# Own tokens as 32 of every 128, causal blocks of 1280 columns, squares added by GpSimd, and FFN1 group sums in strips

**Trace summary.** The page is one execution under the profiler, slowest core; times in us unless marked ns, Lnnn a source line. Parts: engine busy times, 40 slices in busy tenths (PEclk is TensorE's granted clock), DMA queues, the critical chain, the costliest instruction groups (busy, mean ns, idle before and its releaser), DMA issues.

```text
span 2707.8 us, 37113 instructions; the slowest of 8 cores (2696.3 to 2707.8 us)
## 1 busy us (share of the span) xinstructions
PE 2403.5 (89%) x13112; PEld 1107.2 (41%) x13376; DVE 1700.3 (63%) x1968; ACT 1595.5 (59%) x1143; POOL 156.6 (6%) x300
## 2 busy tenths in 40 slices
PE   1999997677777776967999999999999999999999
PEld 1555442122222222423555555555555554444444
DVE  3677354988877842347666666666666665566664
ACT  2555214589999993424656565655656556556462
POOL 0000000000000000000000000000000001000000
PEclk9999998799999998987999999999999999999999
DMA  7444342233444414942444444444434347565650
GB/s 179 144 157 145 62 74 44 47 59 67 70 70 71 77 18 85 222 121 41 69 63 70 64 70 64 65 69 65 68 63 70 64 70 133 106 122 107 115 112 31
DMA packets 62820, 231.08 MB, mean 85 GB/s; under 512 B 7600, under 2 KB 7856, under 8 KB 58544
## 3 DMA queue, kind: packets, MB, share of 16 engines
q0 software_dynamic: 42624, 155.21, 36.3%
q1 hardware_dynamic: 20016, 73.48, 8.0%
HBM read 367.08 MB, written 16.78 MB: 142 GB/s over the span
## 4 chain that ended last, share of the span: by engine, by line
PE 73%; issue 9%; ACT 8%; DVE 6%; DMA 3%; DVEq 0%; ACTq 0%; another core or an unknown queue 0%; POOLq 0%; SPq 0%
PE pq L1043 26%; PE pq L1064 16%; ACT p4b L687 6%; PE pf4t L1043 6%; PE psS L946 4%; PE pq L437 4%; PE pq L570 4%; PE pq L803 3%; PE pf5t L459 2%; PE pf4t L459 2%; DVE part L735 2%; DVE rc_sb L707 2%; DMA xt<-x_all 2%; DMA wob<-wo 1%; PE pf7t L667 1%
## 5 line engine op out<-in xcount | busy, mean ns | idle before, releaser
L1043 PE MATMUL pq<-ln2x,slots 128*128 128x512 bf16 x3183 | 850.4, 382 | 34.5 <-DVE ln2x L888 29.3
L935 ACT ACTIVATE ab<-slots 128x2048 bf16<-128x2048 bf16 x192 | 365.7, 1905 | 207.5 <-DVE slots L997 168.9
L1043 PEld LDWEIGHTS pq<-ln2x,slots 128*128 128x128 bf16 x3280 | 317.4, 98 | 403.7 <-issue 44.9
L1064 PE MATMUL pq<-hn,slots 128*128 128x512 bf16 x2007 | 440.2, 379 | 3.1 <-DVE hn L1137 1.0
L937 ACT ACTIVATE slots<-slots 128x2048 bf16<-128x2048 bf16 x192 | 366.8, 1910 | 17.6
L678 ACT ACTIVATE u<-pq 128x2048 f32<-128x2048 f32 x144 | 270.4, 1878 | 60.5 <-PE pq L626 48.9
L1043 PE MATMUL pf4t<-ln2x,slots 128*128 128x512 bf16 x792 | 300.2, 379 | 1.3
L1064 PEld LDWEIGHTS pq<-hn,slots 128*128 128x128 bf16 x2048 | 200.3, 98 | 242.8 <-issue 1.4
L687 ACT ACTIVATE p4b<-u 128x2048 bf16<-128x2048 f32 x144 | 273.8, 1902 | 0.0
L620 PE MATMUL pq<-qfm,kfm 128*128 128x512 bf16 x558 | 149.7, 387 | 134.6 <-ACT u L678 131.0
L997 DVE TENSOR_TENSOR slots<-ab,slots 128x2048 bf16<-128x2048 bf16 x192 | 235.4, 1226 | 33.9 <-DVE ab L994 33.9
(11 more groups left out here) (105 smaller groups left out, 2168.0 us busy)
## 6 DMA issues: line engine op xcount, KB each, us to landing
slots<-w POOLq DMA_DIRECT2D x192, 512.0 KB, 6.1
xt<-x_all SPq DMA_DIRECT2D x32, 1024.0 KB, 5.3
aw<-w POOLq DMA_DIRECT2D x64, 512.0 KB, 6.2
wqh<-wq POOLq DMA_DIRECT2D x16, 512.0 KB, 5.5
xt_own<-xt_own SPq DMA_DIRECT2D x16, 512.0 KB, 10.1
wob<-wo POOLq DMA_DIRECT2D x16, 512.0 KB, 8.6
x1s<-x SPq DMA_DIRECT2D x16, 512.0 KB, 8.4
x1l<-x1s SPq DMA_DIRECT2D x16, 512.0 KB, 7.4
```

The costliest lines, as they stand in the source:

```text
L935: a.activation(out=ab, in_=w, func=AF.Abs).then_inc(s["q_abs"], 1)
L1043: mm = pe.matmul(self.f1_bank[r % 5], w[:, dc * 128:(dc + 1) * 128], ln2x[:, dc * OWN + tc * 512:dc * OWN + tc * 512 + 512], start=(dc == ...
L1064: mm = pe.matmul(self.f2_bank[2 * (d % 2) + tc], w[:, k * 128:(k + 1) * 128], hn[:, hc * OWN + tc * 512:hc * OWN + tc * 512 + 512], start= ...
```

**Starting point.**

| | before |
|---|---|
| time, median of 3 | 2708.04 us (2706.53 to 2927.92) |
| the profiled execution | 2709.35 us, span 2707.8 us |
| PE / DVE / ACT / POOL busy | 89% / 63% / 59% / 6% |
| tanh (L678), exp (L687), 144 each | 1878 ns and 1902 ns each |
| PE and ACT busy, 650 to 950 us (attention) | 220.2 and 291.6 us of 300 |
| PE and ACT busy, 1250 to 1500 us (FFN1) | 248.4 and 148.4 us of 250 |

**Computes.**

```python
x = x + attn(layernorm(x))     # 16 heads, 4 key groups, width 128, rope
#   scores = 30*tanh(((q @ k.T) + alibi) / sqrt(128) / 30), causal, softmax, @ v, @ Wo + bo
x = x + ffn(layernorm(x))
#   gate, up = split(x @ ternary(w_gate_up).T)      # w_gate_up: 16384 x 2048
#   h = silu(gate) * up;  hn = rms_norm(h)
#   out = hn @ ternary(w_proj).T                    # w_proj: 2048 x 8192
# ternary: groups of 64 weights; scale = mean|w|, w -> clip(round(w/scale), -1, 1)*scale
```

**Patch.** Each core's own tokens are now 32 of every tile of 128 (`128t + 32*lane` and on), so the queries of one k come from four tiles. In the own block, key tile i is met by the queries of tiles i to 3 alone: 512, 384, 256 and 128 columns, together 1280, and only 32 x 32 corners are masked per head, with one small mask. The own block becomes the second of its group for k > 0. The copies of transposed tiles into `q_in` are made for each tile, a quarter as wide. In FFN1 the group sums are made in two steps: four matmuls of 512 columns into strips of 32 partitions (`bd32`), a VectorE reduction over four to 128 columns, and one float32 matmul of 128 columns that adds the strips. The squares go to GpSimd, half an item pair at a time, into a float32 accumulator that TensorE sums once at the end. The first four items use a shorter form of the strips.

```diff
-def own_qtiles(cfg, lane):
-    d = derived(cfg)
-    return [lane + 4 * k for k in range(d["NSLOT"])]
-def qcols(cfg, lane, qc):
-    d = derived(cfg)
-    slots = (range(0, d["NA_SLOTS"]) if qc == 0
-             else range(d["NA_SLOTS"], d["NSLOT"]))
-    cols = []
-    for k in slots:
-        t = lane + 4 * k
-        cols.extend(range(t * 128, t * 128 + 128))
-    return np.array(cols, dtype=np.int64)
+def own_tokens(cfg, lane):
+    return np.concatenate([np.arange(32) + 128 * t + 32 * lane for t in range(cfg["T"] // 128)])
...
-    bd4 = np.kron(np.eye(32), np.ones((4, 4))).astype(BF)
+    bd32 = np.kron(np.eye(32), np.ones((4, 1))).astype(BF)
+    bd4 = np.tile(np.kron(np.eye(32), np.ones((1, 4))), (4, 1)).astype(np.float32)
...
+        rest = np.array([i for i in range(128) if i // 32 != lane])
+        inside = np.concatenate([np.arange(32) + 32 * lane, rest])
+        order = np.concatenate([128 * t + inside for t in range(T // 128)])
...
+            mask=(inside[:, None] <= 32 * lane + np.arange(32)[None, :]).astype(BF), sel=sel,
...
+                a.copy(out=self.q_in_tile(u)[:, 0:8, :], in_=src[:, :, 0:32]).then_inc(s["qi_ev"], 1)
...
+            order = [k - 1, k] + list(range(k - 2, -1, -1)) if k else [0]
             for g in range(4):
-                for b in range(k, -1, -1):
-                    yield k, g, b, b == k, b == 0, n, 4 * k + g
+                for j, b in enumerate(order):
+                    yield k, g, b, j == 0, j == k, n, 4 * k + g
                     n += 1
+    OWN_PS = [512, 128, 1024, 1280]
+    OWN_P = [384, 0, 896, 1152]
...
+    def wide(self, i):
+        return 128 - 32 * i
...
+            else:
+                def keys(i):
+                    at, w = self.OWN_PS[i], 4 * self.wide(i)
+                    pe.matmul(self.pq4[:, at:at + w],
+                              sb["kfm"][:, g * 4096 + (4 * b + i) * 128:g * 4096 + (4 * b + i + 1) * 128],
+                              q.rearrange("p (h n) -> p h n", n=128)[:, :, 32 * i:], start=True, stop=False)
+                def position(i):
+                    at, w = self.OWN_PS[i], 4 * self.wide(i)
+                    r = slice(32 * min(i, 2), 32 * min(i, 2) + 9)
+                    c0 = 1024 if i == 3 else 0
+                    return pe.matmul(self.pq4[:, at:at + w], sb["alk_sb"][r, c0:c0 + 128],
+                                     sb["alm_sb"][r, g * 512:(g + 1) * 512].rearrange(
+                                         "p (h n) -> p h n", n=128)[:, :, 32 * i:], start=False, stop=True)
+                for i in range(3):
+                    keys(i)
+                for i in range(3):
+                    position(i)
+                keys(3)
+                mm = position(3)
             mm.then_inc(s["qk"], 1)
...
         pe.wait_ge(s["exp"], n + 1)
-        if first:
+        if first and hg:
+            pe.wait_ge(s["ctx_cp"], hg)
+            pe.wait_ge(s["den_cp"], hg)
+        p = sb[f"p4b{n % 3}"]
+        v = lambda i: sb["vtm"][:, (4 * b + i) * 512 + g * 128:(4 * b + i) * 512 + g * 128 + 128]
+        if b < k:
+            for i in range(4):
+                pe.matmul(self.ctx_bank, v(i), p[:, i * 512:(i + 1) * 512],
+                          start=(first and i == 0), stop=(last and i == 3))
+            for i in range(4):
+                mm = pe.matmul(self.den_bank[32 * i:32 * i + 32, :], sb["ones_sb"][:, 0:32],
+                               p[:, i * 512:(i + 1) * 512], start=first, stop=last, skip_group_check=True)
+        else:
             pe.wait_ge(s["mask"], hg + 1)
-            if hg:
-                pe.wait_ge(s["ctx_cp"], hg)
-                pe.wait_ge(s["den_cp"], hg)
-        p = sb[f"p4b{n % 3}"]
-        for i in range(4):
-            t = 4 * b + i
-            pe.matmul(self.ctx_bank, sb["vtm"][:, t * 512 + g * 128:t * 512 + g * 128 + 128],
-                      p[:, i * 512:(i + 1) * 512], start=(first and i == 0), stop=(last and i == 3))
-        for i in range(4):
-            mm = pe.matmul(self.den_bank[32 * i:32 * i + 32, :], sb["ones_sb"][:, 0:32],
-                           p[:, i * 512:(i + 1) * 512], start=first, stop=last, skip_group_check=True)
+            for i in range(4):
+                at, w = self.OWN_P[i], 4 * self.wide(i)
+                pe.matmul(self.ctx_bank.rearrange("p (h n) -> p h n", n=128)[:, :, 32 * i:], v(i),
+                          p[:, at:at + w], start=(first and i == 0), stop=(last and i == 3))
+            for i in range(4):
+                at, w = self.OWN_P[i], 4 * self.wide(i)
+                strip = i if k else 0
+                mm = pe.matmul(self.den_bank[32 * strip:32 * strip + 32, :].rearrange(
+                                   "p (h n) -> p h n", n=128)[:, :, 32 * i:], sb["ones_sb"][:, 0:32],
+                               p[:, at:at + w], start=(first and i == 0), stop=last, skip_group_check=True)
         mm.then_inc(s["pv"], 1)
...
+        rows = slice(0, 128) if hg >= 4 else slice(0, 32)
+        pe.matmul(self.bc_bank, sb["sel_sb"][rows, :], sb["den_sb"][rows, :],
+                  start=True, stop=True).then_inc(s["den_bc"], 1)
...
+            src = self.pq4[:, 128:1408] if own[n] else self.pq4[:]
+            a.activation(out=sb[f"u4{n % 2}"][:, 0:1280 if own[n] else 2048], in_=src, func=AF.Tanh,
+                         scale=CS).then_inc(s["tanh"], 1)
...
+            w = 1280 if own[n] else 2048
+            a.activation(out=sb[f"p4b{n % 3}"][:, 0:w], in_=sb[f"u4{n % 2}"][:, 0:w], func=AF.Exp,
                          scale=SOFTCAP).then_inc(s["exp"], 1)
...
+            if k and b == k:
+                self.dve_mask(v, n, hg)
             if last:
                 v.wait_ge(s["pv"], n + 1)
                 if hg:
                 if hg:
                     v.wait_ge(s["ctx"], hg)
                 v.tensor_copy(out=sb["ctx_sb"][:], in_=self.ctx_bank).then_inc(s["ctx_cp"], 1)
-                if hg + 1 < 32:
+                if hg < 3:
...
-        m = (sb["mask_sb"][:].rearrange("p (t q) -> p t q", q=128).unsqueeze(2)
-             .broadcast_to([128, 4, 4, 128]))
+        m = sb["mask_sb"][:, 0:32].unsqueeze(1).broadcast_to([128, 4, 32])
         v.wait_ge(s["exp"], n + 1)
-        v.tensor_tensor(p, p, m, ALU.mult).then_inc(s["mask"], 1)
+        for i in range(4):
+            at, w = self.OWN_P[i], self.wide(i)
+            p = sb[f"p4b{n % 3}"][:, at:at + 4 * w].rearrange("p (h q) -> p h q", h=4)[:, :, 0:32]
+            mm = v.tensor_tensor(p, p, m, ALU.mult)
+        mm.then_inc(s["mask"], 1)
...
-    def pe_group_sum(self, pe, m):
+    def pe_group_parts(self, pe, m):
 
         s, sb = self.s, self.sb
         pe.wait_ge(s["q_abs"], m + 1)
         if m:
+            pe.wait_ge(s["q_cp"], m)
+        if m and m < 4:
             pe.wait_ge(s["q_sc"], m)
-        for k in range(16):
-            mm = pe.matmul(self.psS[:, (m % 2) * 128:(m % 2) * 128 + 128], sb["bd4_sb"][:],
-                           sb[f"ab{m % 2}"][:, k * 128:(k + 1) * 128], start=(k == 0), stop=(k == 15))
-        mm.then_inc(s["q_ps"], 1)
+        if m < 4:
+            for j in range(4):
+                for i in range(4):
+                    mm = pe.matmul(self.psS[32 * i:32 * i + 32, 256:384], sb["bd32_sb"][:],
+                                   sb[f"ab{m % 2}"][:, (4 * i + j) * 128:(4 * i + j + 1) * 128],
+                                   start=(j == 0), stop=(j == 3), skip_group_check=True)
+            mm.then_inc(s["q_pp"], 1)
+            return
+        for i in range(4):
+            mm = pe.matmul(self.part_bank[32 * i:32 * i + 32, :], sb["bd32_sb"][:],
+                           sb[f"ab{m % 2}"][:, i * 512:(i + 1) * 512],
+                           start=True, stop=True, skip_group_check=True)
+        mm.then_inc(s["q_pp"], 1)
+    def dve_parts(self, v, m):
+        s, sb = self.s, self.sb
+        v.wait_ge(s["q_pp"], m + 1)
+        if m:
+            v.wait_ge(s["q_th"], m)
+        if m < 4:
+            v.tensor_copy(out=sb["t32"][:].bitcast(F32), in_=self.psS[:, 256:384]).then_inc(s["q_cp"], 1)
+            return
+        v.reduce_sum(sb["t32"][:].bitcast(F32).unsqueeze(2), self.part_bank.rearrange("p (k n) -> p n k", n=128),
+                     axis=AX.X).then_inc(s["q_cp"], 1)
+    def pe_group_sum(self, pe, m):
+        s, sb = self.s, self.sb
+        pe.wait_ge(s["q_cp"], m + 1)
+        if m:
+            pe.wait_ge(s["q_sc"], m)
+        pe.matmul(self.psS[:, (m % 2) * 128:(m % 2) * 128 + 128], sb["bd4_sb"][:],
+                  sb["t32"][:].bitcast(F32), start=True, stop=True).then_inc(s["q_ps"], 1)
...
+            if m % 2 == 0 and m - 8 < self.n1:
+                self.pool_square(g, (m - 8) // 2)
...
+                if dc == 8 and 4 <= m + 3 < n1 and m >= 1:
+                    self.pe_group_sum(pe, m + 3)
...
-            if m % 2 == 1 and m >= 3:
-                self.pe_rms_sum(pe, m // 2 - 1)
             if m + 4 < n1:
-                self.pe_group_sum(pe, m + 4)
```

(143 more changed lines are left out.)

25 lines of the change are left out of this document (9 added, 16 removed).

**Outcome.** Run time went up by 3.8%.

| | before | after |
|---|---|---|
| median | 2708.31 us (2706.53 to 2927.92) | 2880.45 us (2810.44 to 3090.28) |
| the profiled execution, its span | 2709.35 us, 2707.8 us | 2813.1 us, 2811.6 us |
| ratio of the times | | 1.0381, 95% interval 1.0358 to 1.0405 |
| first to last reciprocal (attention) | 574.4 us | 707.2 us |
| first to last matmul of FFN1 | 1056.2 us | 1029.0 us |

The kernel became 3.8% slower.

What follows compares the result with a forecast made beforehand. The prediction took ScalarE to set attention's pace and gapless TensorE to bound FFN1. It summed 2708 - 45 (FFN1) + 65 (attention) = 2728 us and took 2722 us, range 2670 to 2770.

Steps and rivals of the forecast that it cites:

- forecast as +65 us: Attention: +63 us for 18 groups, +8 for k = 1 and 2, -6 for the rest, together +65 us.
- TensorE would stand about 6 us for it: Attention, second block of a group: TensorE arrives at 876.82, mask ends near 882.7; some 1.6 us hidden behind ScalarE.
- about 3.5 us lost per group: Attention: net loss per group from the mask wait, after the part hidden behind ScalarE and part of its 1.3 us saving.
- The 18 groups priced at 63 us: Attention, from k = 3 to the middle of k = 7: about 3.5 us lost per group, +63 us.
- +8 us together: Attention, groups of k = 1 and 2: a loss of 8 us in all.
- The remaining groups, given -6 us: Attention, groups outside k = 1, 2 and the 18 from k = 3 to mid k = 7: 6 us saved.
- ScalarE's saving of 41 us: Attention, own blocks: 0.65 us less per activation, 1.3 us per head group, 41 us if nothing else waits.
- FFN1, forecast as -45 us: FFN1, TensorE's stream: about 22 us from group sums and 27 us from rms matmuls, ScalarE giving back a few; -45 us.
- 0.15 to 0.2 us were forecast: FFN1, group sums on TensorE: each item gives back this much, times 124, about 22 us.
- The "few us": FFN1: ScalarE's square now waits for GpSimd and may give a few us back.
- the smaller copies into `q_in`: Copies into `q_in`: said to be off TensorE's path, with no time priced.
- The strongest way to the other side: Whole kernel: mask wait mostly in three probability buffers' slack, attention keeps 30 of 41 us, FFN1 gives 50; 2630 us.

**Why the prediction was wrong.**

The forecast was no change clear of 2% (2722 us, between 2670 and 2770); the kernel took 2811 us. The direction in both stages was right, and the terms of both had the wrong size.

**The main cause, forecast as +65 us, measured as +132.8 us.** The change makes the masked own block the second of its head group, and so puts its mask in VectorE's order behind the reciprocal (3.36 us), the normalization (0.69 us) and a weight reduction (3.6 us). The prediction said that TensorE would stand about 6 us for it; it stood 6.05 us at one boundary and 163.7 us in all 28 waits. This is the cause of the measured slowdown: with the own block first again and all the rest of the change kept, the kernel took 2666.6 us, 1.5% less than before, and attention's reciprocals spanned 562.5 instead of 707.2 us. The kernel before with nothing but the own block second took 2879.3 us. And with only the weight reductions moved behind the mask it took 2722.8 us.

**The step that failed: "about 3.5 us lost per group".** It priced the wait, but took TensorE's matmuls behind it at full speed. Behind the wait they run at 1.2 GHz: four score matmuls in 1.89 us instead of 1.02 at one boundary, and ScalarE waits for just these. Behind each of the 26 waits of 3.9 us or more the own block's four matmuls took 0.9 to 1.2 us, against 0.7 us behind the two waits of 2.5 us. The groups of k = 3 to 6 became 5.3 to 6.1 us longer. The 18 groups priced at 63 us lost about 100. With twenty unused matmuls in the wait the granted clock stayed at 0.98, and the groups of k = 3 to 6 were 3.5 to 4.2 us longer than before, near the forecast; attention was 40.1 us shorter than without them. So of the 132.8 us the clock is about 40; the other 93 or so are the wait at full clock, less what the packing saved.

**k = 1 and 2 were undersized.** They were given +8 us together and lost 4 x (3.8 + 3.7) = 30 us. With k = 1 the own block is also the group's last, so the next reciprocal waits for TensorE's products behind the mask: of one such interval of 14.4 us VectorE worked 9.6 us and waited 4.8 us for TensorE, which ran at the half clock. With twenty unused matmuls in the wait these groups were 2.0 and 2.6 us longer than before, not 3.8 and 3.7. That the longer chain explains the part that stays was not tried. The remaining groups, given -6 us, lost 3: the saving in ScalarE's operations did not show there.

**ScalarE's saving of 41 us was overrated as such.** The activations of an own block did become shorter (1.24 and 1.26 us instead of 1.88 and 1.90), but with the own block first, where no mask is waited for, they bought only 574.4 - 562.5 = 12 us of attention: ScalarE's waits for scores were 71.7 us in that kernel and 45.3 us before, which takes back 26. With the own block second, the packing was worth 747.4 - 707.2 = 40 us; that holds also the smaller mask (0.64 instead of 1.23 us) and the own block's narrower matmuls at the half clock (1.22 instead of 1.86 us), so it is not ScalarE's saving alone.

**FFN1, forecast as -45 us, measured as -27.2 us.** The gross gain was rather larger than thought: with GpSimd's additions left out FFN1 took 999.5 us, 56.7 us less than the 1056.2 us of before. An item without waits fell by 0.23 us, from 7.80 to 7.57, where 0.15 to 0.2 us were forecast. The "few us" that ScalarE's wait for GpSimd might give back were about 29 us. ScalarE has to square two halves through one buffer, stands 1.39 us between them for a GpSimd addition of 1.15 us, and then makes the magnitudes that TensorE needs at the end of the item: they come 1.3 us later behind the first square, and TensorE's pair of items takes 15.56 instead of 15.13 us. The prediction had no price for a GpSimd operation and put none in.

**Rightly left out:** the smaller copies into `q_in`. The stages ahead of attention became no longer (first reciprocal at 462.1 us, 466.6 before).

The strongest way to the other side, that the mask wait would fall into slack and give 2630 us, did not come. Even with the own block first, where there is no wait for the mask, the kernel took 2666.6 us.

**What to carry to other kernels.**

When work changes its place in one engine's order, list what that engine does ahead of it and find the moment at which the consumer arrives; a mask of 0.64 us behind 7.7 us of other work costs the wait, not the 0.64. A wait of TensorE can cost more than its length if its next matmuls are on another engine's path, as here by about 40 us: price them at the lower clock too. Before moving a sum to an idle engine through a single buffer, price the hand-over to the engine that must wait for it: here about 27 us of matmuls were taken away and about 29 us given back.

**What the runs showed of the hardware.**

- A wait much shorter than 6 us also brought the half clock. With the weight reductions moved behind the mask TensorE stood 2.53 us; the four score matmuls behind took 1.71 us at one boundary and mostly 1.5 to 1.9 us, once 1.04. With twenty unused matmuls ahead of the wait, 1.68 us stayed idle at one boundary and they took 1.04 us, and so at most; in four groups 3.1 to 3.3 us stayed idle, and there the lower clock came back (1.89 us in two of them).
- VectorE and GpSimd slow each other when both read SBUF: the same GpSimd addition took 1.15 us where VectorE did only short operations and 1.96 us beside VectorE's multiplications, and the multiplication 1.99 instead of 1.23 us. One short VectorE operation of 128x128, which ran into the addition at 1713.30, took 0.48 instead of 0.23 us. The Trainium skill ("SBUF — State Buffer", Who interferes with whom) says that of a VectorE operation with two SBUF inputs and a GpSimd operation that reads SBUF the second to start is held until the first is done. GpSimd's addition ended at 1700.95; held till then, VectorE's would have ended at 1702.18, and it ended at 1702.04: nearly as the Trainium skill has it.
- Four matmuls into strips of 32 partitions with 512 columns each cost 0.33 us together, and a float32 matmul of 128 columns 0.23 us, each from its start to the next start. The strips start 0.31 us behind the matmul ahead of them, 0.09 us later than another full matmul would, so their real price is about 0.42 us.
